# Two heads' scores and maxima on two halves of TensorE's rows, in two PSUM banks

## The diff under test

The stacks of the odd heads move to partitions 64 to 96 of `qs` and `ks`; the even heads stay at partitions 0 to 32, and each stack tensor now has eight heads along its free axis. Each copy into the stacks becomes two of half the heads. In the scores, the products of the two heads of a unit alternate, and each head writes into a bank of its own. A maxima now holds four heads of one tile of queries in two banks: eight of them per batch instead of twelve, four of 1024 elements per partition and four of 512. Batch 0's alternate between banks 2, 3 and banks 4, 5; a later batch's all use banks 4 and 5, so each waits for VectorE's reduction of the one before. Units 2 and 5 have one maxima ahead of the weighing of values and one behind it, the other units from 2 on one behind it.

In the step i = -1, the filler products between the maxima are left out, three filler products instead of four stand ahead of it, and the keys of batch 1 are made inside that step instead of ahead of it.

```diff
-WARM_MAXIMA = 4
+WARM_MAXIMA = 3
...
-MAXU = 3 * H // 4
+MAXU = H // 2
+EARLY_MAXIMA, LATE_MAXIMA = {2: 0, 5: 4}, {2: 1, 3: 2, 4: 3, 5: 5, 6: 6, 7: 7}
...
-        qs = sb("qs", [SROWS, STACKS, H, T], F16)
-        ks = sb("ks", [SROWS, STACKS, H, T], F16)
+        qs = sb("qs", [ODD + SROWS, STACKS, H // 2, T], F16)
+        ks = sb("ks", [ODD + SROWS, STACKS, H // 2, T], F16)
...
-        EX = [PS[:, 2 * n:2 * n + 2, :].rearrange("p a b -> p (a b)") for n in range(2)]
+        EX = [PS[:, 2 * n:2 * n + 2, 0:T + P] for n in range(2)]
...
+        def max_banks(b, v):
+
+            first = 2 if b == 0 and v % 2 == 0 else 4
+            return PS[:, first:first + 2, :]
...
-                eng.dma_start((qs, ks)[n][DH * c:DH * c + DH, b % STACKS, :, :], parts[:, b % 2, n, part, :]).then_inc(
-                    stack_in[b % 2], 16)
+                for side in range(2):
+                    at = ODD * side + DH * c
+                    eng.dma_start((qs, ks)[n][at:at + DH, b % STACKS, :, :], parts[side::2, b % 2, n, part, :]).then_inc(
+                        stack_in[b % 2], 16)
...
-            eng.dma_start(qs[4 * DH:SROWS, b % STACKS, 8 * half:8 * half + 8, :], mneg[:, half, :]).then_inc(
-                m_in[half], 16)
+            for side in range(2):
+                eng.dma_start(qs[ODD * side + 4 * DH:ODD * side + SROWS, b % STACKS, 4 * half:4 * half + 4, :],
+                              mneg[side::2, half, :]).then_inc(m_in[half], 16)
...
-            high_half(act, 1, 1, k_sum, k_hi)
...
-                        act.activation(probs[:, u % RING, :], EX[u % 2][:, 0:CHUNK],
+                        act.activation(probs[:, u % RING, :].rearrange("p (j c) -> p j c", j=2), EX[u % 2],
                                        ACT.Exp, scale=SCALE).then_inc(exp_ok, 1)
...
+                    if falls(i, u, -1, 3):
+                        high_half(act, 1, 1, k_sum, k_hi)
...
             wait(pe, exp_ok, n - 1)
-            for j in range(2):
-                pe.matmul(EX[u % 2][:, T * j:T * j + T], ks[:, b % STACKS, 2 * u + j, 0:P],
-                          qs[:, b % STACKS, 2 * u + j, :], start=True, stop=True)
-            for j in range(2):
-                ins = pe.matmul(EX[u % 2][:, 2 * T + P * j:2 * T + P * j + P], ks[:, b % STACKS, 2 * u + j, P:T],
-                                qs[:, b % STACKS, 2 * u + j, P:T], start=True, stop=True)
+            if b == 0 and u == 1:
+                pe.wait_ge(max_ok, MAXU - 1)
+            for first, keys_of in ((0, slice(0, P)), (P, slice(P, T))):
+                for side in range(2):
+                    of = slice(ODD * side, ODD * side + SROWS)
+                    at = slice(0, T) if first == 0 else slice(T, T + P)
+                    ins = pe.matmul(EX[u % 2][:, side, at], ks[of, b % STACKS, u, keys_of], qs[of, b % STACKS, u, first:T],
+                                    start=True, stop=True)
             ins.then_inc(sc_pe, 1)
...
-            wait(pe, max_ok, n - 1)
-            bank = PS[:, 4 + v % 2, :]
-            g, r = v // 3, v % 3
-            rows = 4 * DH
-            if r < 2:
-                for j in range(2):
-                    h = 4 * g + 2 * r + j
-                    pe.matmul(bank[:, T * j:T * j + T], qs[0:rows, b % STACKS, h, P:T], ks[0:rows, b % STACKS, h, :],
-                              start=(j == 0), stop=False, skip_group_check=True)
-                ins = pe.matmul(bank.rearrange("p (h k) -> p h k", h=2)[:, :, P:T], identb[:], causal[:, 0:2, :],
-                                start=False, stop=True, skip_group_check=True)
-            else:
-                for j in range(4):
-                    h = 4 * g + j
-                    pe.matmul(bank[:, P * j:P * j + P], qs[0:rows, b % STACKS, h, 0:P], ks[0:rows, b % STACKS, h, 0:P],
-                              start=(j == 0), stop=False, skip_group_check=True)
-                ins = pe.matmul(bank, identb[:], causal[:].rearrange("p a b -> p (a b)"),
-                                start=False, stop=True, skip_group_check=True)
+                pe.wait_ge(stack_in[b % 2], 256 * (b // 2 + 1))
+            wait(pe, max_ok, n - 1 if b == 0 else n)
+            g, tile = v // 2, 1 - v % 2
+            first, n = (P, T) if tile else (0, P)
+            for m in range(2):
+                for side in range(2):
+                    of = slice(ODD * side, ODD * side + 4 * DH)
+                    pe.matmul(max_banks(b, v)[:, side, n * m:n * m + n], qs[of, b % STACKS, 2 * g + m, first:first + P],
+                              ks[of, b % STACKS, 2 * g + m, 0:n], start=(m == 0), stop=False, skip_group_check=True)
+            for side in range(2):
+                ins = pe.matmul(max_banks(b, v)[:, side, 0:2 * n].rearrange("p (m k) -> p m k", m=2)[:, :, n - P:n],
+                                identb[:], causal[:], start=False, stop=True, skip_group_check=True)
             ins.then_inc(max_pe, 1)
...
-            keys(pe, 1)
             keep_warm(WARM_MAXIMA, 3)
...
+                    if falls(i, u, -1, 2):
+                        pe.wait_ge(latT_sb, 2)
+                    if u in EARLY_MAXIMA and has(i + 1):
+                        maxima(pe, i + 1, 1 - par, EARLY_MAXIMA[u])
...
-                    if u >= 2 and has(i + 1):
-                        for v in (2 * (u - 2), 2 * (u - 2) + 1):
-                            maxima(pe, i + 1, 1 - par, v)
-                            if not has(i):
-                                keep_warm(1, 3, T)
+                    if u in LATE_MAXIMA and has(i + 1):
+                        maxima(pe, i + 1, 1 - par, LATE_MAXIMA[u])
+                    if falls(i, u, -1, 2):
+                        keys(pe, 1)
...
         def row_max(dve, b, par, v):
             dve.wait_ge(max_pe, MAXU * b + v + 1)
-            bank = PS[:, 4 + v % 2, :]
-            g, r = v // 3, v % 3
-            if r < 2:
-                dve.tensor_reduce(mx[:, par, 1, 4 * g + 2 * r:4 * g + 2 * r + 2],
-                                  bank.rearrange("p (h k) -> p h k", h=2), AX_X, ALU.max).then_inc(max_ok, 1)
-            else:
-                dve.tensor_reduce(mx[:, par, 0, 4 * g:4 * g + 4],
-                                  bank.rearrange("p (h k) -> p h k", h=4), AX_X, ALU.max).then_inc(max_ok, 1)
+            g, tile = v // 2, 1 - v % 2
+            n = T if tile else P
+            dve.tensor_reduce(mx[:, par, tile, 4 * g:4 * g + 4].rearrange("p (m j) -> p m j", j=2),
+                              max_banks(b, v)[:, :, 0:2 * n].rearrange("p j (m k) -> p m j k", m=2),
+                              AX_X, ALU.max).then_inc(max_ok, 1)
 
         def choose(dve, b, step):
 
...
-            rotate(dve, 1, k_bank(1), k_pe, k_tmp, k_sum)
-            low_half(dve, 1, 1, k_hi, k_ok)
...
+                    if falls(i, u, -1, 3):
+                        rotate(dve, 1, k_bank(1), k_pe, k_tmp, k_sum)
+                    if falls(i, u, -1, 4):
+                        low_half(dve, 1, 1, k_hi, k_ok)
...
                     if u >= 2 and has(i + 1):
-                        row_max(dve, i + 1, 1 - par, 2 * (u - 2))
-                        row_max(dve, i + 1, 1 - par, 2 * (u - 2) + 1)
+                        if u in EARLY_MAXIMA:
+                            row_max(dve, i + 1, 1 - par, EARLY_MAXIMA[u])
+                        row_max(dve, i + 1, 1 - par, LATE_MAXIMA[u])
```

More of the change, by code:

```diff
@@ L37 @@
 SROWS = 4 * DH + 1
+ODD = P // 2
 LG, DG = 64 + 4, 128 + 4
@@ L109, in build @@
         identb = sb("identb", [P, P], BF16)
-        ones16 = sb("ones16", [P, STACKS * H * T // P], F16)
-        causal = sb("causal", [P, 4, P], BF16)
+        ones16 = sb("ones16", [P, STACKS * H // 2 * T // P], F16)
+        causal = sb("causal", [P, 2, P], BF16)
         ast = sb("ast", [P, TT, 6])
@@ L374, in _ @@
             sp.wait_ge(ones_ok, 1)
-            sp.dma_start(ks[4 * DH:SROWS, :, :, :], ones16[:]).then_inc(ones_in, 16)
+            for side in range(2):
+                sp.dma_start(ks[ODD * side + 4 * DH:ODD * side + SROWS, :, :, :], ones16[:]).then_inc(ones_in, 16)
             sp.wait_ge(soft_ok, 1)
@@ L415, in negate @@
             act.wait_ge(m_pe, 2 * b + half + 1)
-            wait(act, m_in[half], 16 * b)
+            wait(act, m_in[half], 32 * b)
             act.activation(mneg[:, half, :], MISC[0:H // 2, 0:T], ACT.Copy, scale=-1.0).then_inc(m_neg, 1)
@@ L420, in high_half @@
             act.wait_ge(total, b + 1)
-            wait(act, stack_in[b % 2], 128 * (b // 2))
+            wait(act, stack_in[b % 2], 256 * (b // 2))
             act.activation(parts[:, b % 2, n, 0, :], qk[:], ACT.Copy).then_inc(high, 1)
@@ L632, in mask @@
             pool.wait_ge(exp_ok, n + 1)
-            settle(pool, n)
-            for blocks in (p[:, 0:2 * T].rearrange("p (h q) -> p h q", h=2)[:, :, 0:P],
-                           p[:, 2 * T:CHUNK].rearrange("p (h q) -> p h q", h=2)):
+            heads = p.rearrange("p (j c) -> p j c", j=2)
```

(47 more changed lines are left out.)

## The computation

```
x = x + autocorrelation_attention(layernorm(x), ctx, ctx)
h = rmsnorm(layernorm(x), norm1_w)
q = rope(heads(h @ Wq.T))                        # 16 heads x 256 x 8
latent = layernorm(h @ Wdkv.T) * ln_g + ln_b     # 256 x 64
k, v = rope(heads(latent @ Wuk.T)), heads(latent @ Wuv.T)
scores = where(causal, q k^T / sqrt(8), -inf)
x1 = layernorm(x) + softmax(scores) v @ Wo.T
x2 = x1 + expert[argmax(gate(rmsnorm(x1)))](rmsnorm(x1))
out = x + x2
```

## Baseline

| | |
|---|---|
| time, median of 3 runs | 366.85 us (363.78 to 371.4) |
| the profiled execution's own time | 368.28 us |
| its span | 366.6 us |
| TensorE products (PE) busy | 318.5 us, 87% |
| weight loads (PEld) busy | 223.9 us, 61% |
| VectorE (DVE) busy | 212.3 us, 58% |
| ScalarE (ACT) busy | 122.9 us, 34% |
| GpSimd (POOL) busy | 163.3 us, 45% |
| granted TensorE clock, mean | 0.923 of full speed |

### Its profile

One profiled execution on the slowest core, in us unless ns is written; L12 is line 12 of the kernel. 1 busy time (PEld: TensorE's weight loads), 2 busy tenths in 40 slices (PEclk: granted clock), 3 DMA queues, 4 the chain that ended last, 5 costly groups with the idle time before them and its releaser, 6 DMA issues. The chain is left out here.

```text
span 366.6 us, 6545 instructions
## 1 busy us (share of the span) xinstructions
PE 318.5 (87%) x1937; PEld 223.9 (61%) x1938; DVE 212.3 (58%) x597; ACT 122.9 (34%) x290; POOL 163.3 (45%) x342
## 2 busy tenths in 40 slices
PE   1778777798999999999999989999999975688893
PEld 1423374355666767777667757767767852487883
DVE  4868246364344783883785695684754664255551
ACT  1022122213223535444434534434425421233330
POOL 8598142104213516426514714615427364156664
PEclk9989956598599999999989999999999996899999
DMA  8900211610011011012011011011000013232210
GB/s 279 351 1 1 73 31 29 68 18 4 0 30 30 0 30 29 2 29 58 5 29 31 31 29 30 31 30 32 29 2 30 2 44 100 58 96 85 86 53 18
DMA packets 18509, 17.52 MB, mean 48 GB/s; under 512 B 2080, under 2 KB 16416, under 8 KB 18352
## 3 DMA queue, kind: packets, MB, share of 16 engines
q1 hardware_dynamic: 14576, 8.84, 12.0%
q10 hardware_dynamic: 2528, 5.16, 4.2%
q0 software_dynamic: 1376, 3.16, 2.6%
HBM read 8.77 MB, written 4.29 MB: 36 GB/s over the span
## 5 line engine op out<-in xcount | busy, mean ns | idle before, releaser
L636 POOL TENSOR_SCALAR_AFFINE_SELECT arena<-arena 128x256 f32<-128x256 f32 x128 | 50.4, 419 | 124.9 <-ACT arena L516 124.7
L795 PE MATMUL PS<-arena,vst 128*128 128x256 f32 x256 | 82.8, 406 | 1.0 <-POOL arena L636 1.0
L516 ACT ACTIVATE arena<-PS 128x768 f32<-128x768 f32 x64 | 51.9, 811 | 86.8 <-PE PS L781 86.3
L797 PEld LDWEIGHTS PS<-arena,vst 128*128 128x128 f32 x256 | 50.4, 197 | 7.4
L1184 DVE TENSOR_REDUCE mx<-PS 128x2 f32<-128x512 f32 x64 | 42.8, 685 | 20.5 <-PE PS L816 20.3
L797 PE MATMUL PS<-arena,vst 128*128 128x128 f32 x256 | 50.7, 281 | 0.0
L795 PEld LDWEIGHTS PS<-arena,vst 128*128 128x128 f32 x256 | 40.3, 196 | 7.4 <-issue 2.0
L1169 DVE RECIPROCAL iv<-avs 64x128 f32<-64x128 f32 x32 | 30.1, 945 | 16.1 <-ACT avs L535 14.3
L1096 PE MATMUL PS<-second,vst 128*128 x152 | 32.2, 300 | 0.7 <-ACT vst L582 0.7
L1187 DVE TENSOR_REDUCE mx<-PS 128x4 f32<-128x512 f32 x32 | 22.1, 691 | 16.6 <-PE PS L823 16.4
L929 PE MATMUL PS<-fx,w 128*128 128x512 f32 (+1 forms) x64 | 28.8, 576 | 0.0
(11 more groups left out here) (204 smaller groups left out, 550.0 us busy)
## 6 DMA issues: line engine op xcount, KB each, us to landing
vst<-sorted_rows SPq DMA_DIRECT2D x19, 128.5 KB, 2.0
qs<-parts SPq DMA_DIRECT2D x32, 64.0 KB
ks<-parts SPq DMA_DIRECT2D x30, 64.0 KB
w<-pack ACTq DMA_DIRECT2D x1, 1040.5 KB, 9.5
X<-x SPq DMA_DIRECT2D x4, 256.0 KB, 8.4
second<-pack ACTq DMA_DIRECT2D x4, 256.0 KB, 10.3
w<-pack ACTq DMA_DIRECT2D x1, 674.0 KB, 7.4
sorted_rows<-blank SPq DMA_DIRECT2D x5, 128.5 KB, 5.2
```

Source lines behind the costliest of these rows:

```text
L516: act.activation(probs[:, u % RING, :], EX[u % 2][:, 0:CHUNK], ACT.Exp, scale=SCALE).then_inc(exp_ok, 1)
L636: pool.affine_select(out=blocks, in_=blocks, compare_op=ALU.is_ge, fill=0.0, base=0, pattern=[[0, 2], [1, P]], channel_multiplier=-1).then ...
L795: pe.matmul(out, vst[:, par, 0, h, :], probs[:, u % RING, T * j:T * j + T], start=(h % 8 == 0), stop=False, skip_group_check=True)
L797: ins = pe.matmul(out[:, P:T], vst[:, par, 1, h, :], probs[:, u % RING, 2 * T + P * j:2 * T + P * j + P], start=False, stop=(h % 8 == 7), ...
```

## Forecast, written ahead of the run

The prediction took TensorE to bound the kernel where the change acts. About 10 us from the loop and about 4 us from the first maxima summed to 14 us less, 353 us, with a range of 343 to 365 us.

## On the chip

The edit cost 4.2% of the run time.

The changed kernel takes 382.42 us (median of 4 runs, 380.29 to 390.93) and the kernel before 367.87 us (363.78 to 371.4). The ratio is 1.0415, with a 95% interval of 1.0286 to 1.0544. The profiled execution took 382.6 us, its span is 380.9 us. Some executions of every kernel here run at a lower granted clock and take up to a few per cent longer; ratios and intervals leave these out, medians and ranges don't, and the traces of the kernel before (368.28 us) and of the one with both reductions moved (361.74 us) are of such executions.

What follows compares the result with a forecast made beforehand.

Steps and rivals of the forecast that it cites:

- TensorE bounds the loop, with VectorE behind it: In a 26.0 us stretch of the loop, about one batch, TensorE is busy 24.55 us and VectorE 17.06 us.
- Products of two heads side by side save 4 us per batch on TensorE: Per batch, scores save 1.6 us, products of the maxima 1.9 us, fewer mask steps perhaps 0.5 us; together 4 us.
- A wait of about 2 us in unit 5 and 0.7 us in units 2 and 3: In every batch TensorE idles about 2 us behind unit 5's late reduction, some 0.7 us more in units 2 and 3.
- The clock, kept as the strongest counter and not in the sum: Loop waits of 2 us lower the granted clock more often, products overlap incompletely: 375 us; slower by over 2% 0.08.
- both theories of the slow side: In the loop, TensorE's waits for late reductions cause the low clock, or the low clock has another cause and hides them.
- The sum of a batch: In the loop, 4 us saved on TensorE less the waits for VectorE leaves 1.3 us per batch, about 10 us.
- The first maxima shrink by about 4 us: Ahead of the loop, the first maxima lose their filler; their 12.30 us, with VectorE busy 7.95 us, shrink by about 4 us.
- Twice as many copies stay off the path: The copies into the stacks, twice as many of half the size, stay off the path; no size given.
- the gain capped by VectorE: In the loop, TensorE's saving would give 32 us over eight batches, but waits for VectorE leave about 10 us.

## Looking back

### Why the prediction was wrong

**The main cause.** From batch 1 on the maxima of a batch lost their second buffer. Each now fills both free banks, so TensorE can make none until VectorE has read the last, and in two units of every batch it makes two. VectorE takes its work in program order and had these reductions behind waits and reciprocals: TensorE waited 30.4 us in all for them, up to 3.4 us at a time, and its clock fell behind the gaps. With only the two reductions moved earlier in VectorE's order, every instruction kept, the kernel took 360.8 us instead of 382.4 us; with the maxima put back to twelve of one bank, two banks in turn, and all else of the change kept, it took 359.1 us.

**TensorE bounds the loop, with VectorE behind it.** Right for the kernel before: in five batches of 136.52 us TensorE was busy 133.13 us.

**Products of two heads side by side save 4 us per batch on TensorE.** Nearly right. Four products of 256 columns took 0.33 us where two had taken 0.31 us, a unit's scores 0.27 us instead of 0.43 us. With the reductions moved, at a clock of 0.97, TensorE was busy 116.51 us in five batches against 133.13 us before: 3.3 us per batch. The Trainium skill says the same of the mechanism (TensorE: Matmul & The Clock Gate, Packing small matmuls — row/col tiling): products whose operands lie in different row groups run in the array at the same time. This trace agrees, with the 0.33 us.

**A wait of about 2 us in unit 5 and 0.7 us in units 2 and 3.** The first step that failed, in unit 2. Unit 5 was as forecast: 1.78 us, since VectorE stood 1.57 us for the output projection with a full bank pair before it. Unit 2's wait was 1.5 to 3.4 us, 2.3 us in the mean. The forecast took VectorE to be at most a little behind TensorE there. But ahead of the reduction it had about 3.4 us of other work, two reciprocals of 0.95 us and the small steps between them; in a batch in which only that stood in the way, TensorE waited 1.73 us. In the two batches with the longest waits, 3.31 and 3.44 us, VectorE had also idled over 5 us for GpSimd's token scales before that work; no run took this idle time out. With a third wait of 0.4 to 0.6 us, the waits for the reduction came to 4.7 us per batch instead of 2.7 us. TensorE had 27.3 us without a product in the five batches, 5.5 us per batch, against 0.7 us before and about 3.4 us by the forecast.

**The clock, kept as the strongest counter and not in the sum.** The second step that failed, and the larger: a term put at nothing. The forecast did name the waits as what would lower the clock, and gave slower by over 2% a chance of 0.08. Over the five batches the granted clock was 0.88 instead of 0.99, and TensorE was busy 129.84 us for work that takes 116.51 us at 0.97: 13.3 us, 2.7 us per batch. With filler products put into the gaps, and the waits' cause left alone, it was 0.98 and the five batches took 10.6 us less. So both theories of the slow side were one: the gaps are the cause, the clock their second price. The stretch from which the forecast read a clock of 0.93 before the change was no typical one: over five batches it was 0.99.

**The sum of a batch.** The forecast was 4.0 us less work and 2.7 us more waiting, 1.3 us less. Measured were 3.3 us less work, 4.8 us more without a product and 2.7 us for the clock, 4.1 us more, which are the 20.6 us of the five batches. (This split is bookkeeping of busy and idle time; that the gaps are behind the clock is what the runs above show.) The forecast also took this sum eight times, while only seven batches have their maxima made in the loop; put right, it comes to 10.7 us (8 x 1.6 - 7 x 0.3) instead of about 10.

**The first maxima shrink by about 4 us.** Right by luck in the number. The first scores came 5.5 us earlier, at 80.25 instead of 85.79 us, but the stretch of the first maxima went from 12.29 to 11.81 us only: without fillers it held waits of 1.66 us for a reduction and 1.74 us for the copy of the negated maxima, and the keys of batch 1. What was won is that those keys, with a wait of 2.69 us, no longer stand ahead of it, for which the forecast had no term. The first batch of the loop took 5.0 us less; how much of that is the clock isn't shown, as with the reductions moved the same stretch took 32.74 us, 3.1 us less than before. After the five batches 4.2 us were lost again. The last three waits for the reduction, 4.5 us, stand there, and with the reductions moved that stretch took 109.20 us at the same clock of 0.92, against 112.63 us, and 108.42 us before.

**Twice as many copies stay off the path.** Right in the five batches: no product waits for a copy there. Not ahead of them: 0.31 us for the first keys and 1.74 us for the negated maxima of batch 0, where the kernel before had no such wait. Whether twice as many copies or only the missing fillers brought these out was not tried. With the copies in place and the maxima back in one bank each, the kernel took 359.1 us, so they don't carry the loss.

**What VectorE still limits.** The forecast saw the gain capped by VectorE. With the reductions moved, the waits for them fell to 10.1 us, but 8.9 us came up in products that wait for VectorE's rotation of the queries. VectorE's busy time in five batches was the same all along (93.09 us before, 93.89 us after, 92.44 us with the reductions moved). What TensorE saves may thus go into waiting for one or the other of VectorE's results; this is a reading of these numbers, not a run. The Trainium skill warns of the price in banks (TensorEngine Tiling (Array Packing), Restrictions and Gotchas): packing raises the pressure on PSUM, for row tiles must write to different banks. The trace agrees: the banks that the second head takes are those that made the second buffer, and the waits for the reduction went from none to 30.4 us. What a third bank pair or a shorter VectorE order would give was not tried.

### What to carry to other kernels

Making a producer faster by giving it all of a double buffer at once trades its speed for a wait on the consumer. Before such a change, read in the trace how late the consumer starts, from the moment its input is ready, in every unit and in more than one batch, and sum that: here unit 2 came to 1.5 to 3.4 us where 0.7 us had been assumed for units 2 and 3 together. When two steps must alternate between engines within a unit, put the consumer's step first in its engine's order, ahead of all that waits for something else; moving two instructions per batch was worth 21 us here. And give the clock a term of its own: here 23.9 us more without a product brought 13.3 us more of busy time at the lower clock.

### What the hardware showed that had not been expected

- Two f16 products of 256 columns on 32 partitions each, at partitions 0 and 64 and into different banks, cost together what one costs: 0.33 us for four, start to start, with their weight loads, at full clock.
- With waits of 1.5 to 3.4 us in unit 2 and of 1.78 us in unit 5 of every batch, the granted clock of five batches was 0.88 instead of 0.99; in the stretches read behind one of 1.78 us and one of 3.31 us it was 0.54 and 0.50. With unused products in the gaps, and the products' waits for the reduction down from 30.4 to 11.1 us, it was 0.98.
- A VectorE reduction of 1024 elements per partition out of two banks took 1.21 us and one of 512 took 0.69 us, against 0.69 us for 512 in one bank. So eight reductions instead of twelve save VectorE only 0.6 us per batch (4 x 1.21 + 4 x 0.69 = 7.6 us, 12 x 0.685 = 8.2 us).
